# Scaling and rounding of the feed-forward weights on GpSimd instead of ScalarE, with a new order of instructions on every engine

## The diff under test

`WR` is issued by GpSimd, as one `tensor_scalar` (multiply, add) in place of ScalarE's `activation` with scale and bias; the arithmetic, the buffers and the waits are the same, and the semaphore `rounded` is now counted by GpSimd. ScalarE keeps `WA` and `WQ`. The order of the steps is laid anew on all five engines. On GpSimd all 24 `WR` stand behind the last step of the first attention, with the small steps of the layer norms between them.

```diff
@@ ORDER_TEXT, "act" (first cross attention of batch 0) @@
-        AVE:1.1.14 S:0.2.1.1 S:0.2.2.0 AVE:1.1.15 WR:0-1 S:0.2.2.1 S:0.2.3.0-1 S:0.2.4.0-1 S:0.2.5.0-1 S:0.2.6.0
-        AT:1.0 WQ:0 WR:2 WQ:1 AT:1.1 S:0.2.6.1 WR:3-4 S:0.2.7.0-1 WR:5 WQ:2-4 S:0.2.8.0-1 S:0.2.9.0-1 S:0.2.10.0-1
+        S:0.2.2.0-1 S:0.2.3.0-1 S:0.2.4.0-1 S:0.2.5.0 AT:1.0 S:0.2.5.1 S:0.2.6.0 CS:1 S:0.2.6.1 S:0.2.7.0 AT:1.1
+        WQ:0-1 S:0.2.7.1 S:0.2.8.0-1 S:0.2.9.0-1 S:0.2.10.0-1 S:0.2.11.0 AVE:0.2.0 X1:1.0-1 S:0.2.11.1 WQ:2 S:0.2.12.0
...
@@ ORDER_TEXT, "pool" @@
-        SUB:1.1.14 R1B:1.1 R1N:1.1 SUB:1.1.15 R1B:1.2 R1N:1.2 R1B:1.3 R1N:1.3 VONES:1 LN1S:1.0-1 LN2S:0.0-1 LN2S:1.0-1
-        FV:0.0-1 FV:1.0-1
+        R1B:1.2 R1N:1.2 R1B:1.3 R1N:1.3 WR:0-3 LN1S:1.0 WR:4-5 LN1S:1.1 WR:6-8 VONES:1 WR:9-16 LN2S:0.0-1 WR:17-23
+        LN2S:1.0-1 FV:0.0-1 FV:1.0-1
...
-        rounded = Signal(sem("rounded"), keys("act", "WR"))
+        rounded = Signal(sem("rounded"), keys("pool", "WR"))
...
-                elif kind == "WR":
-
-                    i = s[1]
-                    if i == 0:
-                        act.wait_ge(scale_done.sem, scale_done.at(("WSC",)))
-                    n = 3 * W_PIECES + i
-                    w = i // W_PIECES
-                    act.wait_ge(w_in[n % STAGES].sem, w_in[n % STAGES].at(("WD", n)))
-                    act.activation(w_stage[n % STAGES], w_stage[n % STAGES], ACT.Copy, scale=inv_sc[:, w:w + 1], bias=ROUND)\
-                        .then_inc(rounded.sem, 1)
...
+                elif kind == "WR":
+
+                    i = s[1]
+                    if i == 0:
+                        pool.wait_ge(scale_done.sem, scale_done.at(("WSC",)))
+                    n = 3 * W_PIECES + i
+                    w = i // W_PIECES
+                    pool.wait_ge(w_in[n % STAGES].sem, w_in[n % STAGES].at(("WD", n)))
+                    pool.tensor_scalar(w_stage[n % STAGES], w_stage[n % STAGES], inv_sc[:, w:w + 1], ROUND, ALU.mult, ALU.add)\
+                        .then_inc(rounded.sem, 1)
```

More of the change, by code:

```diff
@@ L73 @@
     "pe": """
[L74 to L113, removed]
+        QKP:0.0.0-1 QKP:0.1.0-1 BT QKP:0.2.0-1 QKP:0.3.0-1 VVP:0.0.0 VVP:0.1.0 VVP:0.0.1 A:0.1.0-4 VVP:0.1.1 A:0.1.5-7
@@ new lines @@
+        T:0.1.0 A:0.1.12 T:0.1.1 A:0.1.13-14 S:0.1.0.0-1 QKP:1.0.0-1 S:0.1.1.0 A:0.1.8 S:0.1.1.1 S:0.1.2.0-1 S:0.1.3.0
+        A:0.1.15 A:0.1.9-10 S:0.1.3.1 AV:0.1.0 A:0.1.11 A:0.1.16 AV:0.1.1 A:0.1.17 T:0.1.2 QKP:1.1.0 A:0.1.18-19
+        AV:0.1.2 S:0.1.4.0 A:0.1.20 S:0.1.4.1 A:0.1.21 S:0.1.5.0-1 A:0.1.22-23 S:0.1.6.0 A:0.1.24 QKP:1.1.1 S:0.1.6.1
+        T:0.1.3 A:0.1.25-26 S:0.1.7.0 AV:0.1.3 S:0.1.7.1 QKP:1.2.0 A:0.1.27-28 AV:0.1.4 S:0.1.8.0-1 S:0.1.9.0
+        A:0.1.29-31 AV:0.1.5 QKP:1.2.1 AV:0.1.6 T:0.1.4 S:0.1.9.1 S:0.1.10.0-1 AV:0.1.7 S:0.1.11.0-1 AV:0.1.8
@@ new lines @@
+        A:1.1.0-2 QKP:1.3.0 S:0.1.12.0-1 S:0.1.13.0 QKP:1.3.1 AV:0.1.9 S:0.1.13.1 S:0.1.14.0 A:1.1.3-5 AV:0.1.10
+        VVP:1.0.0 A:1.1.6-8 VVP:1.0.1 T:1.1.0 A:1.1.9-11 S:0.1.14.1 S:0.1.15.0-1 AV:0.1.11-12 ATP:0.0 A:1.1.12-13
+        S:1.1.0.0-1 S:1.1.1.0 A:1.1.14 VVP:1.1.0 AV:0.1.13 S:1.1.1.1 VVP:1.1.1 AV:0.1.14 A:1.1.15-17 S:1.1.2.0-1
+        S:1.1.3.0 AV:0.1.15 K2P:0.0 A:1.1.18 T:1.1.1 AV:1.1.0 K2P:0.1 S:1.1.3.1 S:1.1.4.0 AV:1.1.1 A:1.1.19-21 V2P:0.0
+        S:1.1.4.1 A:1.1.22-23 S:1.1.5.0 AV:1.1.2 A:1.1.24 ATP:0.1 A:1.1.25-26 S:1.1.5.1 S:1.1.6.0 A:1.1.27 AV:1.1.3
@@ new lines @@
+        OPP:0.0 A:1.1.28-30 S:1.1.6.1 S:1.1.7.0-1 V2P:0.1 AV:1.1.4 A:1.1.31 T:1.1.2 OPP:0.1 T:1.1.3 AV:1.1.5 S:1.1.8.0
+        AV:1.1.6-7 S:1.1.8.1 S:1.1.9.0 Q2P:0.0 S:1.1.9.1 S:1.1.10.0-1 Q2P:0.1 AV:1.1.8 S:1.1.11.0-1 A:0.2.0-3 AV:1.1.9
+        S:1.1.12.0-1 A:0.2.4 S:1.1.13.0 A:0.2.5-6 S:1.1.13.1 S:1.1.14.0 A:0.2.7-8 AV:1.1.10 A:0.2.9-10 AV:1.1.11
+        A:0.2.11-13 S:1.1.14.1 S:1.1.15.0 A:0.2.14-17 S:1.1.15.1 AV:1.1.12 T:0.2.0 WSP AV:1.1.13 A:0.2.18-20
+        AV:1.1.14-15 S:0.2.0.0-1 S:0.2.1.0-1 S:0.2.2.0 A:0.2.21-23 S:0.2.2.1 S:0.2.3.0-1 A:0.2.24 AV:0.2.1 S:0.2.4.0-1
@@ new lines @@
+        ATP:1.0 S:0.2.5.0-1 S:0.2.6.0 A:0.2.25-27 AV:0.2.3 S:0.2.6.1 S:0.2.7.0-1 A:0.2.28-29 ATP:1.1 A:0.2.30-31
+        AV:0.2.5 T:0.2.1 A:0.2.32-33 OPP:1.0 A:0.2.34 S:0.2.8.0 A:0.2.35 S:0.2.8.1 A:0.2.36 OPP:1.1 S:0.2.9.0-1
+        A:0.2.37-38 S:0.2.10.0 A:0.2.39 S:0.2.10.1 S:0.2.11.0 AV:0.2.7 S:0.2.11.1 S:0.2.12.0-1 AV:0.2.9 A:0.2.40-42
+        Q2P:1.0 AV:0.2.11 A:0.2.43-44 S:0.2.13.0-1 XTP:0.0 S:0.2.14.0 A:0.2.45-47 Q2P:1.1 A:0.2.48-49 S:0.2.14.1
+        S:0.2.15.0-1 A:0.2.50-51 V2P:1.0 A:0.2.52-54 V2P:1.1 T:0.2.2 A:0.2.55-57 K2P:1.0 A:0.2.58 S:0.2.16.0-1
@@ new lines @@
+        S:0.2.17.0 A:0.2.59-60 AV:0.2.13 S:0.2.17.1 K2P:1.1 S:0.2.18.0 A:0.2.61 S:0.2.18.1 S:0.2.19.0 A:0.2.62-63
+        AV:0.2.15 S:0.2.19.1 S:0.2.20.0-1 A:1.2.0-2 AV:0.2.17 A:1.2.3-4 S:0.2.21.0 T:0.2.3 S:0.2.21.1 AV:0.2.19
+        A:1.2.5 S:0.2.22.0 A:1.2.6-7 S:0.2.22.1 XTP:0.1 S:0.2.23.0-1 A:1.2.8-9 S:0.2.24.0 A:1.2.10 AV:0.2.21
+        S:0.2.24.1 A:1.2.11-13 S:0.2.25.0-1 S:0.2.26.0 AV:0.2.23 A:1.2.14-15 S:0.2.26.1 S:0.2.27.0 A:1.2.16 XTP:0.2
+        A:1.2.17 S:0.2.27.1 S:0.2.28.0-1 A:1.2.18 AV:0.2.25 S:0.2.29.0-1 S:0.2.30.0 A:1.2.19 OTP:0.0 A:1.2.20
@@ new lines @@
+        S:0.2.30.1 T:1.2.0 S:0.2.31.0 A:1.2.21 AV:0.2.27 S:0.2.31.1 AV:0.2.29 A:1.2.22-24 AV:0.2.31 S:1.2.0.0
+        A:1.2.25-26 S:1.2.0.1 S:1.2.1.0 XTP:0.3 S:1.2.1.1 A:1.2.27 S:1.2.2.0 A:1.2.28-29 S:1.2.2.1 OTP:0.1 A:1.2.30
+        S:1.2.3.0 AV:1.2.1 A:1.2.31 OP2P:0.0 A:1.2.32-33 S:1.2.3.1 S:1.2.4.0-1 OP2P:0.1 S:1.2.5.0 A:1.2.34 AV:1.2.3
+        S:1.2.5.1 S:1.2.6.0 T:1.2.1 A:1.2.35 FTP:0.0 S:1.2.6.1 S:1.2.7.0 AV:1.2.5 S:1.2.7.1 A:1.2.36 FTP:0.1 A:1.2.37
+        S:1.2.8.0-1 A:1.2.38-40 S:1.2.9.0-1 S:1.2.10.0 UGP:0.0 A:1.2.41 AV:1.2.7 A:1.2.42-43 UGP:0.1 S:1.2.10.1
@@ new lines @@
+        AV:1.2.9 A:1.2.44-45 UGP:0.2 S:1.2.11.0 A:1.2.46 S:1.2.11.1 A:1.2.47-48 S:1.2.12.0-1 UGP:0.3 A:1.2.49
+        AV:1.2.11 A:1.2.50-51 S:1.2.13.0-1 XTP:1.0 S:1.2.14.0-1 T:1.2.2 A:1.2.52-53 S:1.2.15.0-1 UGP:0.4 AV:1.2.13
+        A:1.2.54-56 UGP:0.5 S:1.2.16.0-1 A:1.2.57-58 S:1.2.17.0 A:1.2.59 S:1.2.17.1 UGP:0.6 S:1.2.18.0 A:1.2.60-61
+        S:1.2.18.1 S:1.2.19.0 A:1.2.62 S:1.2.19.1 UGP:0.7 S:1.2.20.0 AV:1.2.15 S:1.2.20.1 S:1.2.21.0 A:1.2.63 UGP:0.8
+        AV:1.2.17 S:1.2.21.1 S:1.2.22.0 T:1.2.3 AV:1.2.19 S:1.2.22.1 S:1.2.23.0-1 AV:1.2.21 S:1.2.24.0-1 XTP:1.1
@@ L114 @@
+        S:1.2.25.0-1 AV:1.2.23 S:1.2.26.0-1 S:1.2.27.0 UGP:0.9 S:1.2.27.1 S:1.2.28.0 AV:1.2.25 S:1.2.28.1 S:1.2.29.0-1
+        AV:1.2.27 S:1.2.30.0-1 S:1.2.31.0 AV:1.2.29 S:1.2.31.1 UGP:0.10-11 AV:1.2.31 UGP:0.12 XTP:1.2-3 UGP:0.13-15
+        OTP:1.0-1 DN:0.0.0-3 OP2P:1.0-1 DN:0.1.0-2 FTP:1.0-1 DN:0.1.3 UGP:1.0-15 DN:1.0.0-3 DN:1.1.0-3
     """,
     "act": """
-        W:0 XS:0 W:1-3 BS QK:0.0-1 W:4-5 CS:0 QK:0.2-3 VV:0.0-1 XS:1 W:6 S:0.1.0.0-1 S:0.1.1.0-1 QK:1.0 S:0.1.2.0-1
-        S:0.1.3.0-1 AVE:0.1.0-1 WA:0 QK:1.1 AVE:0.1.2 S:0.1.4.0-1 S:0.1.5.0-1 S:0.1.6.0 AVE:0.1.3 S:0.1.6.1 WA:1
@@ L118 @@
[L118 to L122, removed]
@@ L123 @@
-        AVE:1.1.4 S:1.1.7.0-1 WA:17 AVE:1.1.5 WA:18 AVE:1.1.6 X1:0.0-1 WA:19 AVE:1.1.7 S:1.1.8.0-1 S:1.1.9.0 Q2:0.0
-        CS:1 S:1.1.9.1 Q2:0.1 AVE:1.1.8 S:1.1.10.0-1 S:1.1.11.0-1 S:1.1.12.0-1 S:1.1.13.0 AVE:1.1.9 S:1.1.13.1
-        S:1.1.14.0-1 AVE:1.1.10 WA:20-21 AVE:1.1.11 WA:22-23 AVE:1.1.12-13 S:1.1.15.0-1 S:0.2.0.0-1 S:0.2.1.0
-        AVE:1.1.14 S:0.2.1.1 S:0.2.2.0 AVE:1.1.15 WR:0-1 S:0.2.2.1 S:0.2.3.0-1 S:0.2.4.0-1 S:0.2.5.0-1 S:0.2.6.0
-        AT:1.0 WQ:0 WR:2 WQ:1 AT:1.1 S:0.2.6.1 WR:3-4 S:0.2.7.0-1 WR:5 WQ:2-4 S:0.2.8.0-1 S:0.2.9.0-1 S:0.2.10.0-1
@@ L128 @@
[L128 to L137, removed]
@@ L138 @@
-        S:1.2.24.0-1 S:1.2.25.0 UL:0.4 AVE:1.2.2 S:1.2.25.1 S:1.2.26.0-1 S:1.2.27.0-1 S:1.2.28.0 UG:0.10 S:1.2.28.1
-        S:1.2.29.0-1 S:1.2.30.0-1 WR:20 S:1.2.31.0 UG:0.11 WQ:18 S:1.2.31.1 UL:0.5 UG:0.12 WQ:19-20 AVE:1.2.3 WR:21
-        UG:0.13 WR:22 UG:0.14 WQ:21 UL:0.6 UG:0.15 OT:1.0-1 UL:0.7 WR:23 WQ:22-23 FT:1.0-1 UG:1.0-2 UL:1.0 UG:1.3-5
-        UL:1.1-2 UG:1.6-9 UL:1.3 UG:1.10-11 UL:1.4-5 UG:1.12-15 UL:1.6-7
+        W:0 XS:0 W:1-2 QK:0.0 W:3 BS W:4 CS:0 QK:0.1-3 W:5 VV:0.0-1 XS:1 W:6 S:0.1.0.0-1 S:0.1.1.0-1 S:0.1.2.0-1
@@ new lines @@
+        S:0.1.3.0 QK:1.0 S:0.1.3.1 AVE:0.1.0-1 S:0.1.4.0-1 S:0.1.5.0 AVE:0.1.2 S:0.1.5.1 S:0.1.6.0 QK:1.1 S:0.1.6.1
+        AVE:0.1.3 WA:0 S:0.1.7.0-1 S:0.1.8.0-1 AVE:0.1.4-5 S:0.1.9.0 QK:1.2 AVE:0.1.6 S:0.1.9.1 S:0.1.10.0 AVE:0.1.7
+        S:0.1.10.1 S:0.1.11.0-1 AVE:0.1.8 WA:1-2 S:0.1.12.0-1 QK:1.3 AVE:0.1.9 S:0.1.13.0-1 AVE:0.1.10 WA:3-5
+        S:0.1.14.0 VV:1.0 AVE:0.1.11 S:0.1.14.1 S:0.1.15.0-1 AT:0.0 AVE:0.1.12 WA:6 S:1.1.0.0-1 AVE:0.1.13 S:1.1.1.0-1
+        VV:1.1 AVE:0.1.14 WA:7 AVE:0.1.15 S:1.1.2.0-1 K2:0.0 WA:8-9 S:1.1.3.0 AVE:1.1.0 K2:0.1 WA:10-11 S:1.1.3.1
@@ new lines @@
+        AVE:1.1.1 S:1.1.4.0-1 V2:0.0 S:1.1.5.0 AT:0.1 AVE:1.1.2 WA:12 AVE:1.1.3 WA:13-14 S:1.1.5.1 S:1.1.6.0-1
```

(14 more changed lines are left out.)

52 lines of the change are left out of this document (28 added, 24 removed).

## The program it belongs to

```python
def reference(x, ctx, ...):                    # x, ctx: (16, 256, 512), f32
    x = _layernorm(x + attn(x, Wq, Wk, Wv, Wo, lambdas, subln_weight))   # 16 heads, two 16-wide softmaxes each
    x = _layernorm(x + xattn(x, ctx, Wq, bq, Wk, bk, Wv, bv, Wo, bo))    # along channels: 256 channels, 512 positions, 16 heads
    return _layernorm(x + ffn(x, W_up, W_gate, W_down))

def ternary_quant(w):                          # each of the three ffn weights, 1,048,576 numbers
    scale = jnp.mean(jnp.abs(w)) + 1e-8
    q = jnp.clip(jnp.round(w / scale), -1.0, 1.0) * scale
    return w + jax.lax.stop_gradient(q - w)

def ffn(x, W_up, W_gate, W_down):              # each w has gone through ternary_quant
    hidden = jax.nn.silu(jnp.einsum('bsd,ed->bse', x, wu)) * jnp.einsum('bsd,ed->bse', x, wg)
    return jnp.einsum('bse,de->bsd', hidden, wd)
```

## Where the time went without the edit

| | |
|---|---|
| median of 3 runs | 372.54 us (371.82 to 396.15) |
| the profiled execution | 370.96 us, span of its slowest core 368.9 us |
| spans of the 8 cores | 361.2 to 368.9 us |
| granted clock of TensorE, mean of a core | 0.979 to 1.000 |
| busy: TensorE | 319.5 us (87%) |
| busy: VectorE | 266.1 us (72%) |
| busy: ScalarE | 246.8 us (67%) |
| busy: GpSimd | 105.5 us (29%) |
| `WA`, `WR`, `WQ` on ScalarE (24 pieces each) | 25.3, 27.1 and 26.8 us |

### One profiled run, no edit

How to read it: one execution, slowest core, us unless ns; L and a number is a source line. 1 busy time by engine, 2 the same in 40 slices (tenths; PEclk the granted TensorE clock), 3 DMA queues, 4 the chain that set the end, 5 groups by cost and what they waited for, 6 DMA issues and landing times.

```text
span 368.9 us, 6597 instructions; the slowest of 8 cores (361.2 to 368.9 us)
## 1 busy us (share of the span) xinstructions
PE 319.5 (87%) x2496; PEld 180.6 (49%) x2496; DVE 266.1 (72%) x493; ACT 246.8 (67%) x433; POOL 105.5 (29%) x78
## 2 busy tenths in 40 slices
...
GB/s 172 284 152 213 96 65 264 211 258 136 233 155 103 132 194 119 257 64 156 116 124 99 159 12 132 173 0 3 57 59 57 64 52 2 2 1 2 57 2 57
DMA packets 17905, 41.42 MB, mean 112 GB/s; under 512 B 2897, under 2 KB 9042, under 8 KB 17490
## 3 DMA queue, kind: packets, MB, share of 16 engines
...
## 4 chain that ended last, share of the span: by engine, by line
PE 61%; DVE 18%; DMA 11%; issue 3%; SPq 3%; ACT 2%; POOL 1%; POOLq 0%; ACTq 0%
PE ps_v L723 8%; PE ps_s L703 7%; PE ps_f L585 7%; PE ps_f L786 7%; PE ps_a L678 6%; PE ps_s L786 5%; DVE mcol L1155 4%; DVE mcol L1152 4%; PE ps_s L802 4%; DMA hid<-in_xT 3%; PE ps_a L786 3%; DMA area_ops<-mrow 3%; PE ps_s L585 3%; SPq L549 2%; DMA area_act<-in_w_ffn 2%
## 5 line engine op out<-in xcount | busy, mean ns | idle before, releaser
L930 ACT ACTIVATE area_prob<-ps_s 128x512 f32<-128x512 f32 x192 | 103.5, 609 | 15.0 <-PE ps_s L697 8.2
L1155 DVE TENSOR_REDUCE mcol<-ps_a 128x1 f32<-128x512 f32 x128 | 80.7, 682 | 5.7 <-PE ps_a L678 5.3
L1000 POOL TENSOR_TENSOR area_prob<-area_prob 128x1024 f16<-128x1024 f32 x32 | 63.0, 1984 | 48.4 <-ACT area_prob L930 48.3
L1021 POOL TENSOR_TENSOR rstd<-var,small 128x1 f32<-128x1 f32 x8 | 4.6, 574 | 150.2 <-DVE var L1053 150.2
L1152 DVE TENSOR_REDUCE mcol<-ps_a 128x2 f32<-128x512 f32 x64 | 40.4, 680 | 5.3 <-PE ps_a L673 5.2
L703 PE MATMUL ps_s<-area_ops 128*128 128x512 f16 x128 | 40.6, 390 | 3.7 <-DMA area_ops<-mrow 3.4
L678 PE MATMUL ps_a<-area_ops 127*128 127x512 f16 x128 | 41.4, 384 | 2.8 <-DVE mcol L1155 1.4
L857 ACT ACTIVATE area_act<-area_act,small 128x1024 f32<-128x1024 f32 x24 | 27.1, 1167 | 0.7 <-DMA area_act<-in_w_ffn 0.7
L786 PE MATMUL ps_f<-fx_l,w 128*128 128x256 f16 x120 | 27.0, 272 | 0.0
L786 PE MATMUL ps_f<-fx_h,w 128*128 128x256 f16 x120 | 27.0, 272 | 0.0
L846 ACT ACTIVATE area_act<-area_act 128x1024 f32<-128x1024 f32 x24 | 25.3, 1059 | 2.5 <-DMA area_act<-in_w_ffn 2.5
...
## 6 DMA issues: line engine op xcount, KB each, us to landing
...
```

The source lines that it names most:

```text
L930: act.activation(prob32[t % N32][:, half * BANK:(half + 1) * BANK], bank(s), ACT.Exp, scale=SCALE)\
L1000: pool.tensor_tensor(prob_lo[t % NPL], prob32[t % N32], prob_hi[t % N32], ALU.subtract)\
L1155: dve.tensor_reduce(mcol[:, g, n:n + 1], bank_a(s), AX.X, ALU.max).then_inc(a_free.sem, 1)
```

## A guess before measuring

The prediction took three nearly even engines to bound the cross attention, ScalarE the fullest behind TensorE, with only TensorE's waits for ScalarE on the path. 372.5 - 5.5 = 367 us, range 359 to 375 us.

## On the chip

Faster: a run takes 1.2% less time than it did.

Before 372.31 us (median of 6 runs, 369.42 to 396.15), after 367.30 us (median of 6, 366.09 to 368.81). The ratio after to before is 0.9882, 95% interval 0.9835 to 0.9929: 1.2% or about 4.4 us faster, clear of noise and under 2%. Runs in which some cores had a clearly lower granted clock (one of the six before, 396.15 us) are in the medians and ranges but not in the ratios and the means over several runs, and of the profile of the old first part joined to the new rest the two cores at a clock of 0.91, where the other six had 0.98 to 0.99, are left out. Each ratio is against runs of the kernel before made beside it, so it can differ a little from the quotient of two medians given here.

The account below looks back on a forecast made before the run.

Parts of the forecast that it names:

- I count a third of the 16 us as gained: Cross attention: of about 16 us that TensorE waits for ScalarE over 150 us, 5.5 us would be saved.
- Nothing before 150 us: Ahead of the cross attention, the prediction counted no gain; likewise none in the tail.
- a microsecond or two: Whole kernel: the new order of steps could move the time this much either way.
- the passes fit GpSimd: Cross attention: 24 rounding passes cost GpSimd about 48 us, within some 145 us in which it is free.
- The way to the other side: Cross attention: slow GpSimd f32 passes (say 3.5 us) or slowed VectorE; about 381 us; chance of over 2% slower 0.12.

## Afterwards

### Why the prediction was right in the number and wrong in the place

The kernel was forecast at 367 us, 359 to 375, most likely within 2%; it took 367.3. The sum behind it does not stand.

- **Main cause, shown.** The gain (4.4 us, 1.2%) comes mainly from the new order's first loads and not from moving the rounding: x is loaded ahead of the output weight, and TensorE's first matmul comes at 11.5 instead of 15.0 us (mean of the cores). With this exchange alone the kernel before took 370.27 us, 0.54% less; with it alone undone, the changed kernel was 0.40% faster than before instead of 1.18%. It is thus worth 2.0 to 2.9 us of the slowest core, and 2.4 to 4.3 us of the mean span over all cores and runs (363.0 against 365.4 us with the exchange alone; 365.9 us with it undone against 361.6 with it, where the kernel before has 365.4 to 365.9 in its rounds).
- **The other part, not settled.** With the output weight loaded first again, the new order with the rounding on GpSimd kept 0.40%, 1.5 us, by the ratio (interval 0.03 to 0.78%), and nothing by the mean span, 365.9 us in both. In one profile of each kernel the first attention takes 101.0 us from its first to its last score product with the new order, 105.3 before, but 2.2 us are given back behind it. Two attempts to show that part alone, by joining the new first part to the old rest, lost some 5 us at the joint (103.0 us up to it instead of 101.0, about 225 behind it instead of 222.2).
- **The step that failed: "I count a third of the 16 us as gained".** The prediction took TensorE's waits for ScalarE in the cross attention (6.4 us in 60, scaled to 16 in 150) for something that a less busy ScalarE would shorten. The scaling was fair, 15.9 us from 155 to 300 us as a mean of the cores; a third of 16 is 5.3, not 5.5; but the gain was not there. With the rounding left out of the old order altogether ScalarE was busy 45.2 instead of 56.7 us of those 60, TensorE waited for it exactly as long (4.7 and 1.7 us), and the time was 372.18 us, a ratio of 1.0012 (0.9976 to 1.0047). ScalarE's own waits for TensorE grew from 3.2 to 14.8 us: it ran ahead and stood. TensorE's waits for it are short and many, nine with 0.8 us at most. In the program TensorE starts a score product only when the exponential of an earlier one is out of its bank, so with the steps in the same order such a wait is most likely the delay from one to the other and not ScalarE's load; this reading fits the numbers and was not tested by itself. The page Perfetto Trace Analysis of the Trainium skill (Identifying the Most-Contended Engine) calls the busy share of ScalarE, VectorE and GpSimd a fair measure of how close one is to the roofline, and would have the engine with the highest share optimized first; here taking 11.5 us off ScalarE's 56.7 of 60 (94%) gained nothing, and the measurement decides.
- **"Nothing before 150 us" failed as well.** All of the gain lies there: in the profiles 2.9 us ahead of the first score, 4.3 us in the first attention, and then 2.2 us given back. The diff showed SyncE's three steps exchanged, and a wait of 16.9 us at TensorE's first matmul stood in the profile before; the prediction read neither and allowed the order "a microsecond or two".
- **Moving the passes alone would have been a loss.** In the old order, with only the rounding on GpSimd, the kernel took 374.91 us, 0.85% more: the passes began 6.5 us later, and ScalarE waited 7.9 us for their results. The change as made has no such loss: with the old order up to the last score product of the first attention, the new order with GpSimd takes 220.2 us behind it and the old one with ScalarE 220.0.
- **Right: the passes fit GpSimd.** They were put at 48 us by the two-input pass at 1984 ns and took 27.3, at 1142 ns. The page GPSIMD Engine Reference of the Trainium skill (Engine selection) has two-input work on GpSimd about two times slower than on VectorE and one-input work at about line rate. The trace agrees on one input, 1142 ns for 1024 columns beside 540 ns of VectorE's `tensor_scalar` for 512; with two inputs it shows a factor of 1.6, 1984 ns before beside 1214 ns of VectorE's `tensor_tensor` for the same 1024 columns.
- **The way to the other side did not come**, piece 15 being late by a slow GpSimd: GpSimd waited 77.2 us for loads. Nor did GpSimd slow VectorE in the changed kernel: the maxima took 682 ns before and after, the layer norm passes 535 and 534 (core 0). With the old order and the rounding on GpSimd it did, in four layer norm passes (823 ns on core 0).

That the number came out was luck: 5.5 us were counted for a cause that gave nothing measurable, and 4.4 us were delivered by another.
